# Splitting the score matmuls around the turns of z and of the token norm, and making the token norm ahead of the masked product

**Trace summary.** The page is one execution under the profiler, slowest core; times in us unless marked ns, Lnnn a source line. Parts: engine busy times, 40 slices in busy tenths (PEclk is TensorE's granted clock), DMA queues, the critical chain, the costliest instruction groups (busy, mean ns, idle before and its releaser), DMA issues. The chain is left out here.

```text
span 1644.3 us, 61722 instructions
## 1 busy us (share of the span) xinstructions
PE 1373.2 (84%) x25169; PEld 1095.2 (67%) x25169; DVE 1044.6 (64%) x2724; ACT 839.6 (51%) x1999; POOL 708.7 (43%) x854
## 2 busy tenths in 40 slices
PE   4798998989998989899988998999839998569750
PEld 3576776777776677677766776777628886457640
DVE  3566665756666667878666666768546765546553
ACT  1455565555554556555555555555527674335420
POOL 1243343333343334333665565543227765440555
PEclk9899999999999999999999999999959998979985
DMA  8978777877786778778899898983326886666766
GB/s 307 362 251 279 269 287 255 305 274 264 276 291 240 262 262 303 249 274 297 305 309 313 289 313 300 314 300 134 109 109 226 284 266 215 199 196 202 229 188 200
DMA packets 186533, 423.68 MB, mean 258 GB/s; under 512 B 23984, under 2 KB 89200, under 8 KB 186128
## 3 DMA queue, kind: packets, MB, share of 16 engines
q1 hardware_dynamic: 172160, 381.45, 67.0%
q0 software_dynamic: 14096, 38.29, 7.7%
HBM read 332.26 MB, written 87.39 MB: 255 GB/s over the span
## 5 line engine op out<-in xcount | busy, mean ns | idle before, releaser
L1039 DVE BATCH_NORM_STATS2 st<-xp 128x6 f32<-128x512 f32 x512 | 339.5, 695 | 0.4
L537 POOL TENSOR_TENSOR rs_px<-px_ve,half_neg 128x16 f32<-128x16 f32 x64 | 186.3, 2911 | 290.8 <-DVE px_ve L1044 290.8
L649 ACT ACTIVATE zT<-bank 128x512 f32<-128x512 f32 x256 | 146.1, 598 | 195.5 <-PE bank L872 195.3
L1336 POOL DMA_INDIRECT y<-ys_dram,slot x130 | 127.3, 979 | 165.0 <-DVE fin L1483 91.5
L872 PE MATMUL bank<-ident,z_s 128*128 128x128 f32 x1024 | 160.0, 290 | 26.4 <-issue 25.6
L642 ACT ACTIVATE z_s<-bank 128x512 f32<-128x512 f32 x256 | 138.8, 597 | 62.3 <-PE bank L862 62.3
L623 ACT ACTIVATE u<-bank 128x512 f32<-128x512 f32 x256 | 132.2, 603 | 51.9 <-PE bank L812 51.9
L832 PEld LDWEIGHTS bank<-xc,u 128*32 128x32 f32 x8192 | 127.5, 110 | 35.6 <-issue 23.4
L832 PE MATMUL bank<-xc,u 128*32 128x64 f32 x8192 | 133.8, 220 | 20.7 <-issue 20.2
L872 PEld LDWEIGHTS bank<-ident,z_s 128*128 128x128 f32 x1024 | 118.0, 146 | 48.4 <-issue 41.5
L310 POOL DMA_INDIRECT xs_dram<-xrow,slot x130 | 129.2, 994 | 40.4 <-issue 37.3
(11 more groups left out here) (179 smaller groups left out, 3189.3 us busy)
## 6 DMA issues: line engine op xcount, KB each, us to landing
xp<-xpix SPq DMA_DIRECT2D x256, 512.0 KB
xc<-xg SPq DMA_DIRECT2D x256, 512.0 KB
xt<-xs_dram SPq DMA_DIRECT2D x86, 256.0 KB
ys_dram<-y_s SPq DMA_DIRECT2D x86, 256.0 KB, 3.3
xs_dram<-zero SPq DMA_DIRECT2D x56, 384.0 KB, 8.0
base_dram<-h SPq DMA_DIRECT2D x65, 128.0 KB, 7.9
rows_dram<-tok SPq DMA_DIRECT2D x65, 128.0 KB, 7.7
hb<-base_dram SPq DMA_DIRECT2D x65, 128.0 KB, 3.2
```

The source lines that it names most:

```text
L537: pool.tensor_tensor(rs_px[:, :], px_ve[:, :], half_neg[:, :], ALU.pow).then_inc(s["px_done"], 1)
L649: act.activation(zT[:, c, :, :].rearrange("p h (a r t) -> p r h a t", r=2, t=TS)[:, r, :, :, :], BIG[f][:, :].rearrange("p (a h t) -> p h ...
L1039: dve.bn_stats(st[:, j, :], xp[u.x][:, 2 * j:2 * j + 2, :].rearrange("p i c -> p c i")).then_inc(s["st_done"], 1)
L1336: pool.indirect_dma_start(y[q][0:n, :], None, ys_dram[g], bass.IndirectOffsetOnAxis(ap=slot_u[k][0:n, t:t + 1], axis=0)).then_inc(ga_in[q] ...
```

**Old kernel.**

| | before |
|---|---|
| time, median of 3 runs | 1646.82 us |
| time of the profiled execution | 1646.08 us |
| its span | 1644.3 us |
| TensorE matmul busy | 1373.2 us (84%) |
| VectorE busy | 1044.6 us (64%) |
| ScalarE busy | 839.6 us (51%) |
| GpSimd busy | 708.7 us (43%) |
| mean granted TensorE clock, 300 to 450 us | 0.98 |

**Reference program.**

```
# tokenizer: 32 images, 256 channels, 64x64 pixels, patches of 4x4 = one token each
reduce = mean over the 16 pixels of a patch                    # (b, 256 tokens, 256)
q      = layernorm(reduce) @ Wq.T                              # 8 heads of 32
k, v   = layernorm(pixels) @ Wkv.T
attn   = softmax(q * scale . k)  over the 16 pixels of the patch
h      = reduce + (attn . v) @ proj_w.T + proj_b
# a class token is put ahead of the 256 tokens of each image
# recurrence: along the images (32 steps), x_in = layernorm(h)
state  = tanh(x_in @ W_ih.T + b + state @ W_hh.T);  h = h + state
# mixture of experts: the two best of 8, exact gelu
h      = h + sum over the two experts of weight * (gelu(t @ w1 + b1) @ w2 + b2),  t = layernorm(h)
```

**Change tried.** On TensorE the score is cut into two halves of 64 matmuls. Between them stand all four turns of z and the turn of the token norm; before, the whole score came first, and the turns were spread over the steps behind it, with the turn of the token norm the last. The semaphore of the score is raised after the second half alone. The turn of the normalised means (`turn_rn`) comes after the second half. ScalarE takes its outputs in the new order. VectorE makes the token norm ahead of the masked product, not behind it. The work itself is the same.

```diff
@@ ScalarE, slot
                 if back:
                     zT_out(act, w, 0)
+                if back:
+                    zT_out(act, w, 1)
+                if back:
+                    zT_out(act, w, 2)
+                    zT_out(act, w, 3)
+                if end:
+                    xn_out(act, z)
                 if front:
                     rn_out(act, u)
-                if back:
-                    zT_out(act, w, 1)
-                    zT_out(act, w, 2)
-                    zT_out(act, w, 3)
                 if mid:
                     exps(act, v)
                 if front:
                     q_out(act, u)
-                if end:
-                    xn_out(act, z)
                 if back:
                     a_out(act, w)
@@ TensorE, score
-            def score(pe, u):
-
-                wait_xc(pe, u)
-                wait(pe, s["u_done"], u, 4, 4)
-                wait(pe, s["rep_done"], u, 1, 1)
-                for n in range(4):
+            def score(pe, u, half):
+
+                if half == 0:
+                    wait_xc(pe, u)
+                    wait(pe, s["u_done"], u, 4, 4)
+                    wait(pe, s["rep_done"], u, 1, 1)
+                for n in (2 * half, 2 * half + 1):
...
-                last.then_inc(s["s_ps"], 1)
+                if half == 1:
+                    last.then_inc(s["s_ps"], 1)
@@ TensorE, slot
                 if mid:
-                    score(pe, v)
+                    score(pe, v, 0)
                 if back:
-                    turn_z(pe, w, 0)
-                    turn_z(pe, w, 1)
+                    for f in range(4):
+                        turn_z(pe, w, f)
+                if end:
+                    turn_xn(pe, z)
+                if mid:
+                    score(pe, v, 1)
                 if front:
                     turn_rn(pe, u)
-                if back:
-                    turn_z(pe, w, 2)
                 if mid:
                     fold_patches(pe, v)
-                if back:
-                    turn_z(pe, w, 3)
-                if end:
-                    turn_xn(pe, z)
                 if front:
                     queries(pe, u)
@@ VectorE, slot
                 if late:
                     route_stats(dve, u.k - 4)
+                if end:
+                    token_norm(dve, z)
                 if mid:
                     unmask(dve, v)
-                if end:
-                    token_norm(dve, z)
                 if front:
                     stats(dve, u, [5])
```

**Outcome.** The edit cost 3.4% of the run time.

| | before | after |
|---|---|---|
| time, median of 10 runs each | 1643.41 us | 1699.53 us |
| ratio, with its 95% interval | | 1.034 [1.0313, 1.0367] |
| span of the profiled execution | 1644.3 us | 1695.7 us |
| TensorE matmul busy | 1373.2 us (84%) | 1391.0 us (82%) |

A forecast was written before the change was run, and what follows sets the result against it. TensorE, without slack in the token stage, was taken as the bound: 1.1 us a slot for the delayed queries plus 0.2 us gives 1.3 us in 62 slots, 81 us on 1647 us, so 1728 us, range 1695 to 1768 us.

The forecast's parts named there:

- The main cause: TensorE's turn of the token norm waits for VectorE's norm until 412.81, holding the score's second half; slower by over 1%: 0.92.
- The chain inside a clean slot: Token stage slot: TensorE's wait delays score, masked product, folding and queries, 1.1 us, plus 0.2 us: 1.3 us a slot.
- 1.4 us of idle TensorE: On TensorE, turns of z end near 411.4, the norm is done at 412.81: about 1.4 us idle.
- queries 1.1 us later: On TensorE, the queries start at 415.3 where they started at 414.19 before: 1.1 us a slot.
- 0.2 us on top for the softmax chain and ScalarE's order: VectorE's softmax chain moves back about 1.8 us and ScalarE takes exponentials ahead of the queries' output: 0.2 us added.
- the multiplication by 62 slots: Token stage: 1.3 us in each of 62 slots that hold both, 81 us in all.
- TensorE has no slack there: Long stretch of the token stage: TensorE's largest waits for another engine are 0.3 to 0.5 us a slot.
- The clock: On TensorE, more idle may also cost granted clock, so the range's upper side, to 1768 us, is wider.
- The way to the other side: Token norm ready when TensorE comes, in most slots: time stays at 1647 us; chance of within 1%: 0.05.

**Why the prediction was right, and where its sum was wrong.**

The forecast was slower, 1728 us with a range of 1695 to 1768; measured were 1699.53 us. Direction and range were right, the size was 28 us too much (85 us over the 1643.41 us of the kernel before in the same runs, against 56). That the range held owes something to luck, as told below.

**The main cause is as predicted: TensorE comes to the turn of the token norm before VectorE has made the norm, waits, and the second half of the score, with all that hangs on it, stands behind that wait.** In the changed kernel this wait is 84.7 us in 54 slots, 1.27 us in a clean one. With the norm made early on VectorE and everything else of the change kept, the time was 1634.76 us, 1.001 [0.9975, 1.0045] of the kernel before; with the norm's turn alone put back behind the folding it was 1636.34 us, 0.9994 [0.9952, 1.0035]. Either takes the whole loss away.

**The chain inside a clean slot** (one that no pause lengthens) was forecast link by link: 1.4 us of idle TensorE (measured 1.27), queries 1.1 us later (measured 1.33, as the norm's turn and the second half took until 425.51, 1.5 us from the turn's start, not 1.2), and 0.2 us on top for the softmax chain and ScalarE's order. That last term was not there: the projection of the queries (L812, after the change L813) starts 2.11 us after the queries before (416.30 less 414.19) and 2.09 us after (428.77 less 426.68). VectorE's softmax chain does come 1.74 us later, much as forecast (its last step starts 9.03 us after the means before, 10.77 us after the change), but TensorE takes its result only behind the projection, so it costs nothing. Two small errors cancel, and a clean slot grew by 1.41 us where 1.3 was forecast.

**The step that failed is the multiplication by 62 slots.** It let every slot grow by what a clean one grows by, as if all slots of the kernel before were clean ones of 16.62 us with no idle time that the new wait could replace. Its mean slot was 17.79 us (1120.7 by 63), because TensorE paused 29 times for 0.6 us or more, 51.7 us in all, with no other engine's step and no transfer named as what ends the pause (what the pauses are is told below). After the change 7 such pauses with 7.3 us are left. So of 89 us (63 times 1.41) the stage shows 47. The waits of "issue" stood in the view that the forecast was read from, and the forecast, which said that TensorE has no slack there, did not count them. One of them in the kernel before, and what the granted clock did behind it (first TensorE's timeline, then windows of 2 us: PE, PEld, DVE, ACT and POOL busy, granted clock, DMA share, GB/s):

```profile
430.35 0.38 PE L872 MATMUL bank<-ident,z_s 128*128 128x128 f32 x2 [2.22 <-issue]
```

```profile
430.00:432.00 2.00, 1.65 (x17) 1.10 (x17) 0.73 (x2) 1.02 (x3) 0.00 (x0) 0.83 1.02 370
432.00:434.00 2.00, 2.00 (x10) 2.00 (x11) 1.60 (x5) 1.14 (x3) 0.00 (x0) 0.50 1.09 412
434.00:436.00 2.00, 2.00 (x42) 1.68 (x40) 1.89 (x6) 0.90 (x3) 0.37 (x1) 0.82 1.03 412
```

A pause of 2.22 us is followed by a stretch at 0.50, the lower level (1.2 GHz), and this slot took 19.65 us, 3.0 more than a clean one.

**The clock** was named for the upper side of the range. In the changed kernel it did cost, but late only, in slots in which GpSimd also sends rows by indirect DMA. There VectorE waits 0.55 us for GpSimd's scale of the means, its own step behind that takes 0.81 instead of 0.39 us (as in such slots of the kernel before), the norm comes later, and TensorE's idle grows from 1.27 to 2.29 us. After the change:

```profile
1008.10 0.81 DVE L1063 TENSOR_SCALAR rn<-rT,qmv,q_rs 128x256 f32<-128x256 f32 x1 [0.55 <-POOL q_rs L522]
...
1010.06 0.57 PE L902 MATMUL bank<-ident,xn 128*128 128x128 f32 x2 [2.29 <-DVE xn L1123]
1010.56 1.94 PE L834 MATMUL bank<-xc,u 128*32 128x64 f32 x64
```

```profile
1007.00:1010.00 3.00, 0.77 (x8) 0.53 (x5) 2.37 (x7) 1.56 (x4) 2.00 (x4) 1.00 1.04 397
1010.00:1012.00 2.00, 1.94 (x58) 1.64 (x62) 0.00 (x0) 0.39 (x1) 0.41 (x1) 0.56 0.97 372
1012.00:1014.00 2.00, 1.81 (x31) 0.95 (x24) 1.36 (x3) 0.38 (x1) 0.00 (x0) 0.59 1.10 375
```

The granted clock is 0.56 there, and the second half of the score takes 1.94 us instead of 1.10. That the clock follows how busy the engine has been is also what the Trainium skill says in "TensorE: Matmul & The Clock Gate", section "Part 1: The HAM clock gate"; the drop from 1.00 to 0.56 behind 2.29 us of idle agrees. Such slots are near 20.2 us, against mostly 17.7 to 17.8 us in the same slots of the kernel before. After 1.27 us of idle, the usual case, the clock stayed at 1.00.

Here lies the luck. The 16 late slots together grew by 26.1 us, the 37 slots ahead of them by 11.5 us. Had the late slots grown as slowly as those, by 0.3 us each, the time would have been some 21 us less, near 1678 us (an estimate), under the range. Nothing in the forecast's sum stands for these slots; its doubt about the clock is as near as it came. With the norm made early the same 16 slots took 294.2 us, against 292.2 before and 318.3 after the change, so this part of the loss hangs on the wait for the norm as well.

**The way to the other side** (the norm ready in time, 1647 us) did not come about in the changed kernel. Made to come about, by the early norm, it gave 1634.76 us against 1638.58 us for the kernel before on the same chip, no difference beyond the interval.

**What the pauses are, the traces show: TensorE has run out of instructions.** Two things tie them to the queue that brings these, which moves 204 packets of 16.4 KB in the kernel before. First, the pauses stand whole packets apart. Of the 28 distances between its 29 pauses, counted in the weight loads, matmuls and other instructions recorded on TensorE, each is a multiple of 256 to within one instruction (256, 512, 768, 1279, 2048 and so on). The 52,419 instructions of the whole execution divided by 256 are 204.8. Second, each pause ends 1.2 to 1.6 us after the landing of such a packet, and only 7% of all matmuls start in that stretch behind a landing. Four of the long pauses, in us:

| packet starts | packet has landed | pause ends | after the landing |
|---|---|---|---|
| 162.26 | 163.26 | 164.68 | 1.42 |
| 250.06 | 251.15 | 252.62 | 1.47 |
| 339.04 | 339.92 | 341.43 | 1.51 |
| 427.91 | 428.97 | 430.35 | 1.38 |

It is so in all eight kernels: the 193 pauses stand at multiples of 256 instructions, to within two, and end 0.8 to 1.7 us after a landing. A slot has 716 or 717 instructions, so five slots come to 14 times 256 within an instruction or two, and a boundary falls on the same place of the slot again: hence the regular row of the long pauses.

**Why they went follows in the main from how fast TensorE runs through 256 instructions.** The score is where it is fastest, a weight load and a matmul in 0.016 us, and the whole score is 256 instructions. In the kernel before, 40 of 181 such blocks ran in under 4 us, and 20 of these were followed by a pause, 41.9 of the 51.7 us. In the changed kernel 4 ran in under 4 us, one of them followed by a pause. A wait put ahead of the whole score in the kernel before (77.1 us of idle, 1717.35 us) leaves the score in one piece: 22 blocks under 4 us, 21 followed by a pause, and 33 pauses with 63.4 us in all. That any idle in a slot takes the pauses away is therefore wrong. A wait of about the same total between the halves left 14 such blocks, 10 of them with a pause, and 13 pauses with 17.9 us. With the score cut around two turns of z and no wait there were 28 such blocks and 32 pauses with 43.9 us. What stays open is why shorter pauses also stand behind slower blocks: in the kernel with the norm made early, 19 of its 30.

The Trainium skill, in "Runtime: NRT & Kernel Launch", section "Instruction fetch mechanics", says that an engine's instructions are refilled in blocks of 16 KiB (256 instructions), and that the cost of crossing such a boundary is mostly hidden. The traces agree with the block, 16.4 KB and 256 instructions. The cost was hidden at most boundaries here, but at 29 of 181 in the kernel before TensorE stood idle for 0.6 us or more, 51.7 us in all.

**What to carry to other kernels.**

Before a step is put between two halves of work that another engine waits for, look up when the step's own input is ready; here 0.41 us of VectorE work, ready 1.3 us late, held half a score, its mask and everything behind it. If it has to go there, its input has to be made early, in an idle time of the engine that makes it. When a cost per slot is multiplied by the number of slots, take the mean slot and not the cleanest one, and ask whether the new wait will swallow idle time that the old kernel had anyway. Where an engine stands idle and nothing in the profile ends it, count the instructions from one such pause to the next: here the distances were multiples of 256, the size of one refill.

**What the runs showed that was not expected.**

- TensorE can idle for up to 3.5 us (4.6 in one experiment) at a boundary between two blocks of 256 of its instructions, in a fairly regular row: in the kernel before such pauses of over 2 us end at 164.68, 252.62, 341.43 and 430.35 us, 88 to 89 us apart. With the time behind it at the lower clock such a pause takes more than its own length: 2.22 us of pause, 3.0 us of slot.
- About 80 us of idle in all left 63.4 us of such pauses when it stood ahead of the score, and 17.9 us when it stood inside it.
- A wait of 1.27 us left the granted clock at 1.00, one of 2.29 us was followed by 0.56. Length alone does not decide: the pause of 3.17 us that ends at 996.13 us in the kernel before was followed by 1.00.
